# A language-model layer on one core: the 3-gram index by itself, the first expert product one body earlier, and POOL splitting the weights of experts 2 to 7

## The chip, the cores and the metric

One core of a Trainium2 chip runs the whole layer in one program. The engines are TensorE (PE, with its weight loads as PEld), VectorE (DVE), ScalarE (ACT), GpSimd (POOL) and SyncE (SP, which only starts DMAs here). The metric is the device time of one execution in microseconds (us).

## The reference, cut to what matters

There are 8 sequences of 256 bytes, 2048 tokens of width 128.

```python
# encode: for n in (3..8) hash of n bytes -> row of a table of 25000 x 128
idx = (sum(byte[t+j] * 256**j for j in range(n)) % 25000)
h = W_enc @ concat(byte_emb[byte], mean_n(ngram_emb[n][idx] * sigmoid(gate_n) / n)) + b_enc
# attention: x = layernorm(h); q, k, v = x@Wq, x@Wk, x@Wv
# causal linear attention with a Taylor map (1 + s + s*s/2); h = h + y @ Wo
# experts: x = layernorm(h); probs = softmax over tokens of (x @ Wr)
# per expert: the 1024 tokens with the largest probability are selected
out = h + sum_e prob[e] * selected[e] * (gelu(x@W1[e] + b1[e]) @ W2[e] + b2[e])
```

The kernel computes every expert on all 2048 tokens and weighs by zero where a token isn't selected. The products of the expert stage run in three parts (high x high, low x high, high x low), for which every operand is split into a high part, a rounded copy in the type fp32r, and a low part, the rest.

## The kernel before

**Start.** VectorE computes the hashes from the windows of 8 bytes (lines 627 to 658): it converts the windows to float (L628), copies the first byte (L630), sums byte by byte (L635) and then takes the remainder by steps of three operations (L645 to L649). Each operation waits for the one before. `HASH_GROUPS` has two groups: the indexes of the 3- and 4-grams first, then those of the 5- to 8-grams. POOL waits for `index_ready` and starts 96 gathers (L391 for sequence 0, L400 for the others), 12 for each sequence: six n-grams for each half of 128 tokens. A gather of one sequence goes to one of two buffers; from sequence 2 on POOL waits for `sums_mm` of the sequence two before. ACT rounds the weights of experts 0 and 1 (L514, L516), and VectorE takes their low parts (L735, L737) before the first sequence's rows have come.

**Bodies.** `steps` runs `front_only`, then `body(n)` for the sequences 0 to 7, then `tail_only`. All engines follow the same plan, each in its own fixed order. In body n PE makes the scores of sequence n in two halves, sums the gathered rows of sequence n+1 (L1043), turns and routes sequence n-2 (`transpose_x2`, `router`), finishes the attention of n-1 and projects n+1. `router(n)` waits until both copies and the low part (L784, `xlo_ready`) have been taken from the PSUM bank that it writes. The root of the second layernorm is ACT's square root up to `LATE` and POOL's power (L440) after it, so that ACT needn't change its table back from gelu's.

**Experts.** A unit is one expert on 1024 tokens: 16 units in the order `UNIT_ORDER`. A unit has four parts; part f has a product `hidden(u, f)` and a product `output(u, f)`, each of 6 matmuls over 512 columns. ACT applies gelu (`gelu`, L563), rounds (`high_hidden`, L571), VectorE takes the low part (`low_hidden`, L833), and PE may then run the output product (L1143 to L1145 are the lines of both). The first product is `hidden(0, 0)` in body 7. By `router(7)`, the last router, eight products have been issued: `hidden` (0,0) to (1,0) and `output` (0,0) to (0,2). The units 2 to 7 on VectorE also hold a search for each expert's threshold (L870 to L887). In the unit after the last one of expert e-2, ACT rounds the weights of expert e (`high_weights`, two operations) and POOL takes the low parts (L409, L413). SP loads the weights of expert e when `w2_split` has reached e-1.

**PSUM.** The eight banks are shared: scores use 4 to 7; hidden products alternate between 0-1 and 6-7, output products use 4-5, and the router writes in bank 2 (3 for the last sequence).

## Time and profile before

| | us |
|---|---|
| runs | 354.52, 354.0, 357.24 |
| median | 354.52 |
| profiled execution, own time | 356.11 |
| its span | 354.4 |
| busy: PE / DVE / ACT / POOL | 291.2 / 244.6 / 215.8 / 126.2 |

```profile
## 2 busy tenths in 40 slices
PE   0056967877778687788999999999999999999994
PEld 0054746656565465555777767877777787778772
DVE  5912352764847666556467888988687899898876
ACT  1203351544536344844799889888897887887770
POOL 6777777777777771001000113011040040400000
PEclk9997896999999999969999999999999999999998
```

Each digit is the busy share of 8.9 us in tenths; PEclk is the granted clock of TensorE in tenths of full speed. The first 15 slices are those of the gathers on POOL; from slice 20 on PE is busy throughout. Sections of the page that are quoted below have the form: line, engine, operation, output <- inputs, shapes, count.

### The profile page before, as it was taken

The page shows a single profiled execution, that of the slowest core. Times are in us where ns is not written, and L with a number is a line of the kernel's source. Part 1 is how long each engine was busy: PE and PEld are TensorE (multiplying, and loading weights), DVE is VectorE, ACT ScalarE, POOL GpSimd, SP SyncE. Part 2 cuts the span into 40 slices and gives each one's busy share as a digit, 9 for nine tenths or more (in the row PEclk, how much of TensorE's full clock was granted, in tenths as well). Part 3 has the DMA queues.
Part 4 walks back from the last instruction along what each step waited for, and adds up shares of the span by engine and source line. Part 5 has one row for each costly group of instructions (what it writes and reads, how often), then busy time and mean ns, then how long its engine had stood idle before and what let it go on. Part 6 is the DMA issues. An engine that isn't in the chain of part 4 may idle for free.

```text
span 354.4 us, 5040 instructions
## 1 busy us (share of the span) xinstructions
PE 291.2 (82%) x1781; PEld 226.4 (64%) x1781; DVE 244.6 (69%) x637; ACT 215.8 (61%) x286; POOL 126.2 (36%) x147
## 2 busy tenths in 40 slices
PE   0056967877778687788999999999999999999994
PEld 0054746656565465555777767877777787778772
DVE  5912352764847666556467888988687899898876
ACT  1203351544536344844799889888897887887770
POOL 6777777777777771001000113011040040400000
PEclk9997896999999999969999999999999999999998
DMA  6561211212212120000000012002565050300003
GB/s 124 172 156 52 54 52 52 54 45 54 55 52 54 52 54 2 2 2 0 0 2 0 1 59 61 0 2 61 216 264 179 0 237 0 118 3 0 2 22 96
DMA packets 13690, 21.35 MB, mean 60 GB/s; under 512 B 2849, under 2 KB 10018, under 8 KB 12578
## 3 DMA queue, kind: packets, MB, share of 16 engines
q1 hardware_dynamic: 10594, 14.74, 12.6%
q0 software_dynamic: 3072, 6.30, 7.0%
q8 instruction: 14, 0.23, 0.3%
q14 instruction: 10, 0.08, 0.1%
HBM read 19.92 MB, written 1.11 MB: 59 GB/s over the span
## 4 chain that ended last, share of the span: by engine, by line
PE 43%; POOL 27%; DVE 12%; issue 10%; ACT 5%; DMA 1%; ACTq 0%; DVEq 0%
POOL arena L400 23%; PE psum L1143 13%; PE psum L1145 12%; PE psum L1144 12%; DVE hid_lo L833 4%; POOL arena L391 4%; DVE hits L874 3%; ACT hid_hi L571 2%; ACT hid L563 1%; PE psum L1101 1%; DVE base L870 1%; DMA arena<-in_table,index 1%; PE psum L1124 1%; DVE acc L947 1%; DMA win_i<-in_windows 1%
## 5 line engine op out<-in xcount | busy, mean ns | idle before, releaser
L833 DVE TENSOR_TENSOR hid_lo<-hid,hid_hi 128x1024 fp32r<-128x1024 f32 x64 | 81.1, 1272 | 19.1 <-ACT hid_hi L571 18.6
L400 POOL DMA_INDIRECT arena<-in_table,index x84 | 82.5, 982 | 25.6 <-issue 25.6
L563 ACT ACTIVATE hid<-psum,b 128x1024 f32<-128x1024 f32 x64 | 71.2, 1113 | 30.1 <-PE psum L1145 29.7
L571 ACT ACTIVATE hid_hi<-hid 128x1024 fp32r<-128x1024 f32 x64 | 67.8, 1060 | 1.7
L1143 PE MATMUL psum<-hid_hi,w_hi 128*128 128x512 f32 x128 | 52.1, 407 | 3.9 <-DVE hid_lo L833 3.1
L409 POOL TENSOR_TENSOR w_lo<-w_in,w_hi 128x512 fp32r<-128x512 f32 x6 | 11.7, 1956 | 120.7 <-ACT w_hi L514 120.7
L1143 PE MATMUL psum<-x_hi,w_hi 128*128 128x512 f32 x128 | 51.7, 404 | 0.0
L1145 PE MATMUL psum<-x_lo,w_hi 128*128 128x512 f32 x128 | 50.4, 394 | 0.0
L1144 PE MATMUL psum<-x_hi,w_lo 128*128 128x512 f32 x128 | 50.3, 393 | 0.0
L1145 PE MATMUL psum<-hid_lo,w_hi 128*128 128x512 f32 x128 | 50.0, 391 | 0.0
L1144 PE MATMUL psum<-hid_hi,w_lo 128*128 128x512 f32 x128 | 50.0, 390 | 0.0
L1043 PE MATMUL psum<-arena 128*128 128x128 f32 x192 | 29.8, 309 | 24.2 <-DMA arena<-in_table,index 24.2
L1043 PEld LDWEIGHTS psum<-arena 128*128 128x128 f32 x192 | 26.0, 212 | 27.6 <-DMA arena<-in_table,index 17.3
L462 ACT ACTIVATE arena<-psum 128x768 f32<-128x768 f32 x32 | 25.1, 809 | 18.1 <-PE psum L1082 17.7
L1143 PEld LDWEIGHTS psum<-hid_hi,w_hi 128*128 128x128 f32 x128 | 24.0, 187 | 14.0 <-DVE hid_lo L833 5.9
L751 DVE SCALAR_TENSOR_TENSOR arena<-arena,tri 128x512 f32<-128x512 f32 x32 | 22.0, 688 | 12.2 <-ACT arena L462 12.2
L1145 PEld LDWEIGHTS psum<-x_lo,w_hi 128*128 128x128 f32 x128 | 24.3, 190 | 5.3
L1143 PEld LDWEIGHTS psum<-x_hi,w_hi 128*128 128x128 f32 x128 | 24.4, 191 | 5.1 <-issue 0.4
L1144 PEld LDWEIGHTS psum<-x_hi,w_lo 128*128 128x128 f32 x128 | 24.4, 190 | 4.7
L1145 PEld LDWEIGHTS psum<-hid_lo,w_hi 128*128 128x128 f32 x128 | 24.0, 188 | 5.2
L1144 PEld LDWEIGHTS psum<-hid_hi,w_lo 128*128 128x128 f32 x128 | 24.1, 188 | 4.2
L456 ACT ACTIVATE mean_t<-psum 128x256 f32<-128x256 f32 x8 | 3.1, 384 | 37.0 <-PE psum L1043 37.0
(169 smaller groups left out, 415.8 us busy)
## 6 DMA issues: line engine op xcount, KB each, us to landing
w_bc<-weights_scratch SPq DMA_DIRECT2D x8, 1024.0 KB, 5.6
w_in<-in_w SPq DMA_DIRECT2D x16, 256.0 KB, 3.2
arena<-in_table,index POOLq DMA_INDIRECT x96, 2.6
out<-w_bc SPq DMA_DIRECT2D x4, 256.0 KB, 2.3
w_bc<-in_x_flat SPq DMA_DIRECT2D x1, 512.0 KB, 5.7
win_i<-in_windows SPq DMA_DIRECT2D x1, 64.0 KB, 2.0
encb<-in_enc_byte_t SPq DMA_DIRECT2D x1, 64.0 KB
encn<-in_enc_ngram_t SPq DMA_DIRECT2D x1, 64.0 KB
```

The costliest lines, as they stand in the source:

```text
L391: nc.gpsimd.indirect_dma_start(rows[:, 0, a * NG + k, :], None, table, bass.IndirectOffsetOnAxis(ap=index[:, a, k:k + 1], axis=0))\
L400: nc.gpsimd.indirect_dma_start(rows[:, n % 2, a * NG + k, :], None, table, bass.IndirectOffsetOnAxis(ap=index[:, n * HALVES + a, k:k + 1], ...
L409: nc.gpsimd.tensor_tensor(w1_lo[:, par, :], w1_in[:, par, :], w1_hi[:, par, :].bitcast(F32), ALU.subtract)\
L462: nc.scalar.activation(probs[:, i, :, :], psum[:, 4 + 2 * (i % 2):6 + 2 * (i % 2), 0:3 * P], ACT.Square, bias=1.0, scale=0.25).then_inc(s[ ...
L563: nc.scalar.activation(hid[:, g % HID_SLOTS, :], ps_hid[g % 2], ACT.Gelu, bias=b1[:, UNIT_ORDER[u][0], f:f + 1]).then_inc(s["hid_ready"], 1)
L571: nc.scalar.activation(hid_hi[:, f, :], hid[:, g % HID_SLOTS, :], ACT.Copy)\
L751: V.scalar_tensor_tensor(out=d, in0=d, scalar=1.0, in1=tri[:].rearrange("p a q -> p (a q)").unsqueeze(1).to_broadcast([P, 2, 2 * P]), op0= ...
L833: V.tensor_tensor(hid_lo[:, f, :], hid[:, g % HID_SLOTS, :], hid_hi[:, f, :].bitcast(F32), ALU.subtract).then_inc(s["low_ready"], 1)
L1043: ins = mm(ps_sums[:, half(a)], rows[:, n % 2, a * NG + k, :], gate_diag[:, a, k, :], start=k == 0, stop=k == NG - 1)
L1143: mm(o, wh, xh, start=first, stop=False)
L1144: mm(o, wl, xh, start=False, stop=False)
L1145: return mm(o, wh, xl, start=False, stop=last)
```

## The change

Seven things are changed together.

1. `HASH_GROUPS` gets a group for the 3-gram alone. VectorE reads the integer windows directly (no conversion, no copy), the last remainder step has one wait less, and POOL has a helper `gather` with the order: sequence 0's 3-grams, its 4-grams, the first gather of sequence 1, and then the rest of sequence 0.
2. VectorE's `low_weights(0)` and `low_weights(1)` move from the start into bodies 6 and 7.
3. PSUM: hidden products use banks 4-5 and 0-1, output products 6-7, and the router writes in bank 0 for the sequences 0 to 4. With that, these routers no longer wait for the second copy and the low part; `output_project` and `transpose_x` get waits in their place.
4. `hidden(0, 0)`, its gelu and its rounding move from body 7 into body 6; the products after it move up, so that ten stand before `router(7)`, with `hidden(1, 1)` and `output(0, 3)`.
5. `LATE` goes from 6 to 5: POOL computes the root for sequence 5 too.
6. VectorE's and ACT's orders in body 7, in the tail and in unit 1 follow that; `low_hidden(0, 3)` comes after `tail_normalise(7)`.
7. POOL makes the high and the low part of the weights of experts 2 to 7 (`split_weights`); ACT no longer does.

```diff
-HASH_GROUPS = (((0, 2), (12, 0)), ((2, NG), (38, 25, 12, 0)))
+HASH_GROUPS = (((0, 1), (0,)), ((1, 2), (12, 0)), ((2, NG), (38, 25, 12, 0)))
-LATE = BATCH - 2
+LATE = BATCH - 3
...
-            return psum[0:EXPERTS, 3 if n == BATCH - 1 else 2, 0:SEQ]
+            return psum[0:EXPERTS, 0 if n < BATCH - 3 else 3 if n == BATCH - 1 else 2, 0:SEQ]
-        ps_hid = [... for pair in (0, 3)]
-        ps_out = psum[:, 4:6, :].rearrange("p b t -> p (b t)")
+        ps_hid = [... for pair in (2, 0)]
+        ps_out = psum[:, 6:8, :].rearrange("p b t -> p (b t)")
...
             for group, ((first, end), _) in enumerate(HASH_GROUPS):
+                if group == len(HASH_GROUPS) - 1:
+                    gather(1, 0, 0)
                 pool.wait_ge(s["index_ready"], group + 1)
...
-            def low_weights(e):
+            def split_weights(e):
                 par = e % 2
-                pool.wait_ge(s["whi_ready"], 2 * e + 1)
+                pool.wait_ge(w_landed[par], 32 * (e // 2 + 1))
+                pool.wait_ge(s["oe_mm"], (UNIT_ORDER.index((e - 2, PARTS - 1)) + 1) * FT)
+                nc.gpsimd.tensor_copy(w1_hi[:, par, :], w1_in[:, par, :]).then_inc(link.sem, 1)
+                pool.wait_ge(link.sem, link.next())
                 nc.gpsimd.tensor_tensor(w1_lo[:, par, :], ..., ALU.subtract).then_inc(s["w1_split"], 1)
-                pool.wait_ge(s["whi_ready"], 2 * e + 2)
+                nc.gpsimd.tensor_copy(w2_hi[:, par, :, :], w2_in[:, par, :, :]).then_inc(link.sem, 1)
+                pool.wait_ge(link.sem, link.next())
                 nc.gpsimd.tensor_tensor(w2_lo[:, par, :, :], ..., ALU.subtract).then_inc(s["w2_split"], 1)
...  ScalarE, body(n)
-                else:
-                    act.wait_ge(s["in_ffn"], 48)
-                    gelu(0, 0)
...
-                if n + 1 == BATCH:
-                    high_hidden(0, 0)
...
                 square(n, 3)
+                if n + 2 == BATCH:
+                    act.wait_ge(s["in_ffn"], 48)
+                    gelu(0, 0)
                 if n + 1 < BATCH:
                     xt_copy(n + 1)
...
                     qk_copies(n + 1)
+                    if n + 2 == BATCH:
+                        high_hidden(0, 0)
                 else:
                     gelu(0, 1)
+                    high_hidden(0, 1)
                 o_copy(n)
...  VectorE, the start
-            V.tensor_copy(win[:], win_i[:]).then_inc(link.sem, 1)
-            V.tensor_copy(hsum[:, 0, :], win[:, :, 0]).then_inc(link.sem, 1)
-                    V.scalar_tensor_tensor(out=hsum[:, j, :], in0=win[:, :, j], scalar=256.0 ** j,
+                    V.scalar_tensor_tensor(out=hsum[:, j, :], in0=win_i[:, :, j], scalar=256.0 ** j,
...
-                V.tensor_tensor(rem, rem, neg, ALU.add).then_inc(link.sem, 1)
-                dve.wait_ge(s["masks"], 1)
-                V.tensor_tensor(index[:, :, first:end], rem, row0[:, :, first:end], ALU.add)
+                if first == 0:
+                    dve.wait_ge(s["masks"], 1)
+                V.tensor_tensor(q, rem, row0[:, :, first:end], ALU.add).then_inc(link.sem, 1)
+                V.tensor_tensor(index[:, :, first:end], q, neg, ALU.add).then_inc(s["index_ready"], 1)
...  VectorE, body(n), after weigh(n, 1)
+                if n >= BATCH - 2:
+                    low_weights(n - (BATCH - 2))
...  TensorE
             def transpose_x(n):
+                if n >= 3:
+                    pe.wait_ge(s["log_ready"], n - 2)
             def scores(n, odd):
+                if n + 1 == BATCH and not odd:
+                    pe.wait_ge(s["hid_ready"], 1)
             def output_project(n):
-                if n:
+                if n > BATCH - 3:
                     pe.wait_ge(s["log_ready"], n)
+                elif n:
+                    pe.wait_ge(s["x2_ready"], 2 * n)
+                    pe.wait_ge(s["xlo_ready"], n)
             def router(n):
-                if n == BATCH - 1: ... x2_ready 2n+1, else x2_ready 2n+2 and xlo_ready n+1
+                pe.wait_ge(s["x2_ready"], 2 * n + 1)
+                if n < BATCH - 3:
+                    pe.wait_ge(s["sums_ready"], n + 4)
+                elif n < BATCH - 1:
+                    pe.wait_ge(s["x2_ready"], 2 * n + 2)
+                    pe.wait_ge(s["xlo_ready"], n + 1)
...  TensorE, body(n) and tail_only
+                    hidden(0, 1)          # body 7, after scores(7, 0)
-                    hidden(0, 0)          # body 7, after transpose_x2(5)
+                if n + 2 == BATCH:
+                    hidden(0, 0)          # body 6, before attend(6, 0)
-                    hidden(0, 1)          # body 7, before attend(7, 1)
+                    hidden(0, 2)
+                output(0, 0)              # first in the tail
-                hidden(0, 2)
+                hidden(0, 3)
-                output(0, 0)
+                output(0, 1)
-                hidden(0, 3)
-                output(0, 1)
                 hidden(1, 0)
                 output(0, 2)
+                transpose_x2(BATCH - 1)
+                hidden(1, 1)
+                output(0, 3)
                 router(BATCH - 1)
```

## Rows read from the trace of the kernel before

**Rows 1.** page, part 4: the chain that ended last, by line

```profile
POOL arena L400 23%; PE psum L1143 13%; PE psum L1145 12%; PE psum L1144 12%; DVE hid_lo L833 4%; POOL arena L391 4%; DVE hits L874 3%; ACT hid_hi L571 2%; ACT hid L563 1%; PE psum L1101 1%; DVE base L870 1%; DMA arena<-in_table,index 1%; PE psum L1124 1%; DVE acc L947 1%; DMA win_i<-in_windows 1%
```

**Rows 2.** groups of POOL: line, engine, operation, count | busy us, mean ns | idle

```profile
L400 POOL DMA_INDIRECT arena<-in_table,index x84 | 82.5, 982 | 25.6 <-issue 25.6
...
L413 POOL TENSOR_TENSOR w_lo<-w_in,w_hi 128x512 fp32r<-128x512 f32 x6 | 10.7, 1787 | 0.0
...
L434 POOL CAST same_bf<-same 128x128 bf16<-128x128 f32 x1 | 0.3, 291 | 0.1
```

**Rows 3.** timeline, 130 to 141 us (start us, duration us, engine, line, operation)

```profile
130.28 0.69 DVE L751 SCALAR_TENSOR_TENSOR arena<-arena,tri 128x512 f32<-128x512 f32 x1 [1.27 <-ACT arena L462]
130.59 1.20 POOL L400 DMA_INDIRECT arena<-in_table,index  x1 [0.30 <-issue]
...
133.41 0.71 PE L1043 MATMUL psum<-arena 128*128 128x128 f32 x4 [1.62 <-DMA arena<-in_table,index]
...
137.02 0.41 DVE L784 TENSOR_TENSOR x_lo<-psum,x_hi 128x256 fp32r<-128x256 f32 x1
...
137.58 0.59 PE L1139 MATMUL psum<-xn_t,wr 128*8 128x256 f32 x2 [0.96 <-DVE x_lo L784]
...
140.85 0.39 ACT L473 ACTIVATE xn_t<-psum 128x256 f32<-128x256 f32 x1 [1.19 <-PE psum L1060]
```

**Rows 4.** waits of PE from 171 us on: total us, times, longest

```profile
PE psum L1143 <- DVE hid_lo L833: 3.1, 5, 0.9
```

**Rows 5.** stretches: busy us (x instructions) of PE, PEld, DVE, ACT, POOL; PEclk; DMA

```profile
151.00:157.00 6.00, 5.43 (x31) 3.55 (x34) 3.83 (x13) 1.30 (x4) 0.73 (x1) 0.50 0.01 3
278.00:289.00 11.00, 10.89 (x48) 8.60 (x47) 10.03 (x8) 9.41 (x10) 4.36 (x2) 1.00 0.35 144
```

**Rows 6.** timeline, start to 12 us

```profile
2.83 0.23 DVE L628 CAST win<-win_i 128x128 f32<-128x128 int32 x1 [2.83 <-DMA win_i<-in_windows]
...
3.42 0.61 DVE L635 SCALAR_TENSOR_TENSOR hsum<-win,hsum 128x16 f32<-128x16 f32 x3
...
3.96 0.13 POOL L384 IOTA byte_row<- 64x1 f32 x1
...
5.83 0.19 DVE L657 TENSOR_TENSOR index<-hrem,row 128x32 int32<-128x32 f32 x1
...
6.32 1.21 POOL L391 DMA_INDIRECT arena<-in_table,index  x1 [2.23 <-DVE index L657]
...
10.86 0.22 DVE L657 TENSOR_TENSOR index<-hrem,row 128x64 int32<-128x64 f32 x1
```

**Rows 7.** timeline, 16 to 20 us, weights of experts 0 and 1

```profile
16.62 0.67 DVE L735 TENSOR_TENSOR w_lo<-w_in,w_hi 128x512 fp32r<-128x512 f32 x1
16.89 3.03 POOL L391 DMA_INDIRECT arena<-in_table,index  x1 [0.30 <-issue]
...
18.42 0.67 DVE L737 TENSOR_TENSOR w_lo<-w_in,w_hi 128x512 fp32r<-128x512 f32 x1
...
20.23 0.94 POOL L391 DMA_INDIRECT arena<-in_table,index  x1 [0.31 <-issue]
```

**Rows 8.** timeline, 146 to 172 us, last body and tail

```profile
146.36 1.28 ACT L563 ACT_TABLE_LOAD   x1 [0.20 <-PE psum L1145]
...
147.65 1.11 ACT L563 ACTIVATE hid<-psum,b 128x1024 f32<-128x1024 f32 x1
...
149.92 0.59 PE L1139 MATMUL psum<-xn_t,wr 128*8 128x256 f32 x2 [2.34 <-DVE x_lo L784]
...
155.87 0.73 POOL L440 TENSOR_TENSOR rstd<-vareps,neg_half 128x2 f32<-128x2 f32 x1 [21.88 <-DVE vareps L704]
...
165.73 1.60 POOL L440 TENSOR_TENSOR rstd<-vareps,neg_half 128x2 f32<-128x2 f32 x1 [9.13 <-DVE vareps L704]
...
171.13 0.60 PE L1139 MATMUL psum<-xn_t,wr 128*8 128x256 f32 x2
```

**Rows 9.** timeline, 202 us, VectorE beside POOL's work on the weights of expert 2

```profile
202.64 1.27 DVE L870 TENSOR_TENSOR base<-marks,cand 128x8 int32<-128x8 int32 x1
```

More of the change, by code:

```diff
@@ L385, in _, with gather @@
                            allow_small_or_imprecise_dtypes=True).then_inc(s["masks"], 1)
+            def gather(n, row_group, k):
+                a = ROW_GROUPS[row_group][0]
+                nc.gpsimd.indirect_dma_start(
+                    rows[:, n % 2, a * NG + k, :], None, table,
+                    bass.IndirectOffsetOnAxis(ap=index[:, n * HALVES + a, k:k + 1], axis=0))\
+                    .then_inc(rows_landed[n % 2][row_group], 16)
             for group, ((first, end), _) in enumerate(HASH_GROUPS):
+                if group == len(HASH_GROUPS) - 1:
+                    gather(1, 0, 0)
                 pool.wait_ge(s["index_ready"], group + 1)
@@ L390, in _ @@
                     for k in range(max(first, low), min(end, high)):
-                        nc.gpsimd.indirect_dma_start(
-                            rows[:, 0, a * NG + k, :], None, table,
-                            bass.IndirectOffsetOnAxis(ap=index[:, a, k:k + 1], axis=0))\
-                            .then_inc(rows_landed[0][row_group], 16)
+                        gather(0, row_group, k)
             for n in range(1, BATCH):
@@ L442, in _ @@
             for e in range(2, EXPERTS):
-                low_weights(e)
+                split_weights(e)
         @block.scalar
@@ L581, in tail_only @@
             def tail_only():
-                high_hidden(0, 1)
+                gelu(0, 2)
                 x2_copies(BATCH - 2)
+                high_hidden(0, 2)
                 yt_copy(BATCH - 1)
-                gelu(0, 2)
                 log_copy(BATCH - 2)
-                high_hidden(0, 2)
                 gelu(0, 3)
+                high_hidden(0, 3)
+                gelu(1, 0)
                 x2_copies(BATCH - 1)
-                high_hidden(0, 3)
+                high_hidden(1, 0)
+                gelu(1, 1)
                 log_copy(BATCH - 1)
+                high_hidden(1, 1)
             def key_exp():
@@ L601, in _ @@
                 high_weights(e)
+                high_weights_2(e)
             steps(front_only, body, tail_only)
             for u in range(1, UNITS):
-                gelu(u, 0)
-                high_hidden(u, 0)
-                gelu(u, 1)
+                if u > 1:
+                    gelu(u, 0)
+                    high_hidden(u, 0)
+                    gelu(u, 1)
                 if u <= HELD_UNITS:
                     hold(u - 1)
-                high_hidden(u, 1)
-                for e in range(2, EXPERTS):
-                    if UNIT_ORDER[u - 1] == (e - 2, PARTS - 1):
-                        high_weights(e)
+                if u > 1:
+                    high_hidden(u, 1)
                 gelu(u, 2)
@@ L651, in _ @@
                     h = rem
-                V.tensor_scalar(neg, rem, 0.0, float(VOCAB), ALU.is_lt, ALU.mult).then_inc(link.sem, 1)
+                V.tensor_scalar(neg, rem, 0.0, float(VOCAB), ALU.is_lt, ALU.mult)
+                if first == 0:
+                    dve.wait_ge(s["masks"], 1)
+                V.tensor_tensor(q, rem, row0[:, :, first:end], ALU.add).then_inc(link.sem, 1)
                 dve.wait_ge(link.sem, link.next())
-                V.tensor_tensor(rem, rem, neg, ALU.add).then_inc(link.sem, 1)
-                dve.wait_ge(link.sem, link.next())
-                dve.wait_ge(s["masks"], 1)
-                V.tensor_tensor(index[:, :, first:end], rem, row0[:, :, first:end], ALU.add)\
-                    .then_inc(s["index_ready"], 1)
+                V.tensor_tensor(index[:, :, first:end], q, neg, ALU.add).then_inc(s["index_ready"], 1)
             dve.wait_ge(s["gate_exp"], 1)
@@ L793, in front_only @@
                 onehots(0)
-                low_weights(0)
-                low_weights(1)
                 chain = Chain("front_chain")
@@ L1292, in _ @@
                     sum_counts(step - 1)
-                hidden(u, 1)
-                output(u - 1, 3)
+                if u > 1:
+                    hidden(u, 1)
+                    output(u - 1, 3)
+                hidden(u, 2)
                 if u == 1:
                     keys()
-                hidden(u, 2)
                 if FIRST_SEARCH <= u < TIES_UNIT:
```

42 lines of the change are left out of this document (20 added, 22 removed).

## The prediction

> **What bounds the kernel now.** I read the chain of waits first: 27% of it is POOL's gathers, and most of the rest is TensorE's products [rows 1]. The reader sees two regimes. Up to about 131 us the gathers run one behind the other: a mean of 0.982 us each, where an undisturbed one takes about 0.945, and 25.6 us of gaps over 84, 0.30 each [rows 2]. So a gather is 1.25 us. TensorE waits 1.62 us for the last two of them [rows 3], and what is saved ahead of that point is saved in full. From about 171 us TensorE is never idle except for VectorE's low parts, 3.1 us in all [rows 4]; a product of six matmuls takes 11.0 / 48 x 6 = 1.375 us [rows 5]. So a product that is done before that point is 1.375 us off the end. Between them lies a stretch in which all engines wait for each other; there I walked the new order by hand.
>
> **The change part by part, against the profiled execution.**
>
> *The first index.* Windows have landed at 2.83; the conversion and the copy take until 3.42, then 11 chained steps lead to the index at 5.83, 0.22 each, and the gather starts 0.49 after that start [rows 6]. After: 2 sums and 3 remainder steps, 2.83 + 5 x 0.22 = 3.93. The next two don't wait for each other, but the masks are ready only at about 4.1 (the iota ends at 4.09); 4.15 and one more step: 4.37, first gather at 4.86 instead of 6.32. That is 1.46 us earlier. The 4-gram index then needs one sum, six remainder steps and two more, to about 6.5; it is wanted after two gathers at 7.6, so it is hidden. The index of the other four took 10.86 - 5.83 = 5.03 us [rows 6]; after 6.3 that is 11.2, and POOL can go on at 11.7. Five gathers keep it busy from 4.86 until 4.86 + 0.27 (the first is longer, 1.21) + 5 x 1.25 = 11.4. So 0.3 is given back. Net: **-1.15**, between -0.9 (integer input slower by a few steps) and -1.46.
>
> *Sequence 0's rows* are complete one gather later in the queue (1.25), but the stream has slack against the bodies (1.62 in body 6), and sequence 0 gains more than that by this section and the next. I cost it at nothing.
>
> *Low weights out of the gather stream.* Four two-input operations of 0.67, the first at 16.62 and the last from 18.42 to 19.09; the gather that started at 16.89 took 3.03 and ended 0.83 after the last of them, while its follower took 0.94 [rows 7]. The reader sees a gather that stands until VectorE has finished. A gain of 3.03 - 0.95 = **-2.08**. The same operations in body 6 come after `weigh(6, 1)`, near 131 us in the old clock; the last gather starts at 130.59 [rows 3] and has then begun, so no gather is left to be held: zero, at worst +1.3 (two of them against one gather). In the Trainium skill, "SBUF — State Buffer", section "Who interferes with whom", a `tensor_tensor` takes only the read side of the pair that VectorE and GpSimd share, and descriptor generation is said (inferred) to need the write side; by that the gather wouldn't have stood, and this term would be 0 and not -2.08. The row speaks against it.
>
> *Other collisions.* The mask of 0.69 at 130.28 made the gather at 130.59 take 1.20 [rows 3]; over the 84 gathers the excess is 82.5 - 84 x 0.945 = 3.1 us [rows 2]. The bodies get shorter by some 0.6 us after the router, so masks fall elsewhere among the gathers. Between nothing of this excess and twice it: -3.1 to +3.1, and I take **+0.4**, since the old places look fairly lucky.
>
> *Body 6.* `router(4)` waited 0.96 for the low part [rows 3]; now it goes at once. That pays for part of `hidden(0, 0)` (1.375), which stands before `attend(6, 0)`: about even there. But ACT has gelu with its table load before `xt_copy(7)`: the product ends at about 139.2, plus 1.28 and 1.11 [rows 8], so the copy starts at 141.6 and not at 140.85 [rows 3]: +0.7 for the projection and all after it. `high_hidden(0, 0)` then delays the first squares of body 7 to +1.0.
>
> *Body 7.* The table load, gelu and rounding have gone from ACT's order between its squares, where they stood at 146.36 [rows 8], but VectorE has `low_weights(1)`, 2 x 0.67 less the overlap, before `divide(6)` and the low part for which `router(5)` waited 2.34 us until 149.92 [rows 8]. I walk it to 150.85, +0.93. TensorE is then as idle as before (2.4 us against 2.3), and the half clock that follows (PEclk 0.50 from 151 to 157 us [rows 5]) comes as before.
>
> *Tail.* `output(0, 0)` fills part of the wait for `o_copy(7)`; `output_project(7)` comes at +1.05. POOL's power took 0.73 alone but 1.60 beside `low_hidden(0, 3)` [rows 8], which now comes after it: -0.87. So `transpose_x2(7)` and `router(7)` stand at about +0.1 against 171.13 [rows 8], with ten products done rather than eight: 0.1 - 2 x 1.375 = **-2.65**. Bounds: -3.3 if `xt_copy(7)` isn't late, -0.5 if what is now +1 at `router(5)` stays.
>
> *Root of sequence 5 on POOL:* POOL is free after its last gather; 0.73 [rows 8] instead of a root and a reciprocal on the two others, +0.3 in front of `values(7)`, which has more slack than that: nothing. If the cover is gone it costs 0.3.
>
> *DMAs.* SP loads experts 2 and 3 when `w2_split` reaches 1 and 2, now after 131 us instead of at 18. They are wanted from 200 us on: nothing. They no longer run beside the first gathers, nothing either, since those wait for POOL.
>
> *POOL makes both parts.* Four operations for each of six experts where there were two. No row shows a copy of 512 columns on POOL. From below a cast of 128 columns, 0.29 [rows 2]; from above the subtraction of 512, 1.79 [rows 2]. I take 0.7, as it is nearer the cast in kind. POOL starts at the end of the last output product instead of after ACT, so the low parts are not later than today. What it costs lies on VectorE: an operation on eight columns took 1.27 beside L409 [rows 9], where one on 32 takes 0.19 [rows 6], some 1.1 lost. In the search that loss is part of the 3.1 us of TensorE's waits [rows 4]. One more such collision in some of the six experts, less what ACT's relief brings: **+0.7** in all, between -3.1 (all these waits go) and the slow rival's price. ACT's own relief I cost at nothing, since TensorE waits for VectorE there.
>
> *Sum:* -1.15 - 2.08 + 0.4 - 2.65 + 0.7 = -4.8 on 356.11, so 351.3 for that execution. It was 1.6 above the median of the three runs, 354.52; against the median: **349.7**.
>
> **The rivals.**
>
> *The half clock stays away.* If the denser order keeps TensorE at full clock after body 7, 5.43 us of work at PEclk 0.50 [rows 5] becomes half, -2.7: 347.0. For it: more products in front. Against: my walk leaves the same idle stretch. 0.14.
>
> *Another half-clock stretch, or the walk comes out late.* Waits of body 7 that I set at +0.9 grow, or the clock stays down for twice as long: +2.7, 352.4. For it: ACT and VectorE orders in body 7 are both tight. 0.17.
>
> *The low weights never held the gather.* By the port rule named above another cause held it, which would remain: -2.08 falls away and the time is 351.8. Against it stands that the end of the gather follows the end of the last subtraction by 0.83. 0.05.
>
> *Slower: POOL and VectorE block each other.* In the experts' units each POOL operation holds VectorE's two-input operations. If a copy holds it like a subtraction, two more operations cost 2 x 1.1 = 2.2 us per expert. VectorE has 11.00 - 10.03 = 0.97 us free per unit [rows 5]; what goes beyond is TensorE's, and with POOL held in turn it may be 1.5 per expert. Six times that is +9 against the -5.5 of the rest: 358.0. It decides from about 0.9 us per expert on. For it: [rows 9]. Against: most of VectorE's work in the search has one input. The Trainium skill, same page and section, says that the second to issue blocks fully until the first is done, which [rows 9] show for one operation; whether for copies no row here shows. 0.12.
>
> **How the numbers follow.** My forecast has 0.52, with a spread of about 1.8 us from the collision term and the tail. One per cent is 3.5 us, and a measurement of this kernel can hardly tell less from no change. Faster by more than that is below 351.0: three quarters of the forecast (0.39), all of the clock rival, a few hundredths of the others, 0.58. Slower by over 1%, above 358.1: half of the last rival and a little, 0.08. Between: 0.34. The range goes from 346.8 (the clock rival) to 353.4 (the late walk and one bound of the collisions), and leaves out the slow rival and the edges.
>
> **What would show it.** The first gather at about 4.9 us, one short wait of POOL before the gathers of the 5- to 8-grams, and no gather above 2 us; if the long one is still there beside other work, the second term is wrong. The last gather about 3 us earlier. In body 6 the gap between `router(4)` and the scores gone and `xt_copy(7)` behind a table load. `router(7)` with ten products before it, some 3 us earlier than 171.1. TensorE's waits for L833 in the expert stage: 3.1 us becoming 3 to 5 bears out the last term, above 8 would be the slow rival.

## The result and the profile after

| | before | after |
|---|---|---|
| median of 20 runs each | 355.37 | 352.71 |
| lowest to highest | 352.76 to 357.24 | 350.61 to 356.39 |
| profiled execution, own time (span) | 356.11 (354.4) | 352.33 (350.6) |
| busy PE / DVE / ACT / POOL | 291.2 / 244.6 / 215.8 / 126.2 | 293.3 / 246.6 / 209.3 / 134.4 |

The ratio of after to before is 0.9929, with a 95% interval of 0.9902 to 0.9956: 2.5 us faster, where the sum had 4.8. The median is 352.71, where the forecast was 349.7. The ratio leaves out three executions of the kernel after (355.99 to 356.39) that count as slow. The two profiled executions differ by 3.8. Before's lies 0.7 above its median and after's 0.4 below its own, which is the 1.1 between the two figures.

The timeline of the kernel after, from the start to the router of sequence 5 (start us, duration us, engine, line, operation, in brackets the idle time before and what ended it):

```profile
4.86 1.21 POOL L388 DMA_INDIRECT arena<-in_table,index  x1 [0.78 <-DVE index L669]
...
11.37 0.94 POOL L388 DMA_INDIRECT arena<-in_table,index  x1 [0.30 <-DVE index L669]
...
16.44 0.94 POOL L388 DMA_INDIRECT arena<-in_table,index  x1 [0.30 <-issue]
...
126.82 1.22 POOL L388 DMA_INDIRECT arena<-in_table,index  x1 [0.30 <-issue]
...
127.86 0.33 SPq L316 DMA_DIRECT2D w_in<-in_w  x1
...
130.48 1.22 PE L1054 MATMUL psum<-arena 128*128 128x128 f32 x4 [2.52 <-DMA arena<-in_table,index]
...
136.11 0.60 PE L1158 MATMUL psum<-xn_t,wr 128*8 128x256 f32 x2
...
150.31 0.59 PE L1158 MATMUL psum<-xn_t,wr 128*8 128x256 f32 x2 [2.32 <-DVE x_lo L795]
```

The first gather starts at 4.86 instead of 6.32 [rows 6], and the one that stood for 3.03 us [rows 7] is gone. The last gather starts at 126.82 instead of 130.59 [rows 3], 3.77 earlier. (The file of the kernel after is longer, so its line numbers are others: L388 is the gather.) But PE sums its rows 2.44 us after the gather's end, not 1.62, so that only 2.93 arrive (133.41 to 130.48). `router(4)` now follows the scores at once; `router(5)` still waits 2.3 us.

The groups of POOL (line, engine, operation, count | busy us, mean ns | idle before):

```profile
L388 POOL DMA_INDIRECT arena<-in_table,index x96 | 94.2, 982 | 29.7 <-issue 28.6
...
L421 POOL TENSOR_TENSOR w_lo<-w_in,w_hi 128x512 fp32r<-128x512 f32 x6 | 12.9, 2146 | 0.5
L416 POOL TENSOR_TENSOR w_lo<-w_in,w_hi 128x512 fp32r<-128x512 f32 x6 | 7.8, 1293 | 0.5
L419 POOL CAST w_hi<-w_in 128x512 fp32r<-128x512 f32 x6 | 6.7, 1110 | 0.0
L414 POOL CAST w_hi<-w_in 128x512 fp32r<-128x512 f32 x6 | 6.0, 1006 | 108.3 <-PE psum L1164 108.3
```

Two operations per expert (L409 and L413 before, L416 and L421 after) have become four, 33.4 us busy in all.

The experts' stage starts with the search for the thresholds of three experts. I take it from the first to the tenth count on PE. The stretches of before and of after (stretch, length, busy us of PE, PEld, DVE, ACT, POOL; PEclk; DMA):

```profile
189.26:244.06 54.80, 52.86 (x233) 41.20 (x232) 47.84 (x190) 47.94 (x49) 9.43 (x6) 1.00 0.10 30
```
```profile
182.88:240.80 57.92, 53.87 (x232) 40.95 (x232) 51.39 (x190) 45.76 (x43) 15.90 (x12) 1.00 0.10 28
```

The same products and the same 190 operations of VectorE take 3.1 us longer. VectorE is busy 3.6 us more with them, and PE's waits for `hid_lo` within the stretch grow from 1.9 to 4.0. So the account of the profiled pair, each a difference of two times in the traces, is:

| reached | before | after | gained so far |
|---|---|---|---|
| start of the last gather | 130.59 | 126.82 | 3.77 |
| PE sums the last rows | 133.41 | 130.48 | 2.93 |
| `router(7)` (eight, ten products before it) | 171.13 | 168.03 | 3.10 |
| first count | 189.26 | 182.88 | 6.38 |
| tenth count | 244.06 | 240.80 | 3.26 |
| end of the span | 354.4 | 350.6 | 3.8 |

Half of what has been gained is lost in the search, where only part 7 of the change does anything. How it is lost stands in the timeline of after, 193 to 202 us, expert 2:

```profile
192.68 1.22 DVE L844 TENSOR_TENSOR hid_lo<-hid,hid_hi 128x1024 fp32r<-128x1024 f32 x1
...
193.06 1.31 POOL L414 CAST w_hi<-w_in 128x512 fp32r<-128x512 f32 x1 [28.84 <-PE psum L1164]
...
194.45 1.30 POOL L416 TENSOR_TENSOR w_lo<-w_in,w_hi 128x512 fp32r<-128x512 f32 x1
...
194.74 1.03 DVE L898 TENSOR_TENSOR cand<-base,digit_at 128x8 int32<-128x8 int32 x1
...
195.69 0.61 POOL L419 CAST w_hi<-w_in 128x512 fp32r<-128x512 f32 x1
195.80 1.58 DVE L844 TENSOR_TENSOR hid_lo<-hid,hid_hi 128x1024 fp32r<-128x1024 f32 x1
...
196.38 2.14 POOL L421 TENSOR_TENSOR w_lo<-w_in,w_hi 128x512 fp32r<-128x512 f32 x1
...
197.30 1.24 DVE L881 TENSOR_TENSOR base<-marks,cand 128x8 int32<-128x8 int32 x1
...
201.61 0.50 PE L1162 MATMUL psum<-hid_hi,w_hi 128*128 128x512 f32 x1 [1.16 <-DVE hid_lo L844]
...
203.74 0.17 DVE L898 TENSOR_TENSOR cand<-base,digit_at 128x8 int32<-128x8 int32 x1
```

POOL's four operations stand from 193.06 to 198.52, beside operations of VectorE that read two tiles in SBUF. The first copy starts while a `hid_lo` runs, and takes 1.31 instead of 0.61. `cand` takes 1.03 and `base` 1.24; at the next digit (203.74 and 203.94), with POOL idle, each takes 0.17. `hid_lo` takes 1.58 instead of 1.22. The counts (L885, one input) take the 0.33 to 0.34 each that they take elsewhere. They end at 200.34, the low part behind them is late, and PE waits 1.16 us for it. This is the blocking of [rows 9], twice per search expert instead of once.

The Trainium skill ("SBUF — State Buffer", section "Who interferes with whom") says that two-input operations of VectorE and POOL's reads of SBUF shut each other out for a whole operation, and that one-input operations outside the two-port modes don't take part. These rows agree with both.

### The profile page after: what moved, and what is told of

Same layout as the page of the kernel before. It is cut to its first block, busy times and chain, and to the rows that moved or that the text cites. A ratio compares the mean times of both kernels' runs of the same rounds, so it can differ in the third digit from the quotient of the medians.

```text
span 350.6 us, 5047 instructions
## 1 busy us (share of the span) xinstructions
PE 293.3 (84%) x1781; PEld 228.3 (65%) x1781; DVE 246.6 (70%) x640; ACT 209.3 (60%) x273; POOL 134.4 (38%) x160
## 4 chain that ended last, share of the span: by engine, by line
PE 48%; POOL 27%; DVE 11%; issue 10%; DMA 2%; ACT 1%; ACTq 0%
POOL arena L388 27%; PE psum L1162 15%; PE psum L1164 14%; PE psum L1163 14%; DVE hid_lo L844 3%; DVE hits L885 2%; DMA arena<-in_table,index 1%; DVE base L881 1%; DVE cand L898 1%; PE psum L1158 1%; ACT hid_hi L583 1%; DMA win_i<-in_windows 1%; PE psum L1116 0%; DVE acc L958 0%; PE psum L1307 0%
## 5 line engine op out<-in xcount | busy, mean ns | idle before, releaser
L388 POOL DMA_INDIRECT arena<-in_table,index x96 | 94.2, 982 | 29.7 <-issue 28.6
L844 DVE TENSOR_TENSOR hid_lo<-hid,hid_hi 128x1024 fp32r<-128x1024 f32 x64 | 83.7, 1313 | 16.0 <-ACT hid_hi L583 15.5
L414 POOL CAST w_hi<-w_in 128x512 fp32r<-128x512 f32 x6 | 6.0, 1006 | 108.3 <-PE psum L1164 108.3
L464 ACT ACTIVATE mean_t<-psum 128x256 f32<-128x256 f32 x8 | 3.1, 384 | 35.4 <-PE psum L1054 35.4
```

The costliest lines, as they stand in the source:

```text
L388: nc.gpsimd.indirect_dma_start(rows[:, n % 2, a * NG + k, :], None, table, bass.IndirectOffsetOnAxis(ap=index[:, n * HALVES + a, k:k + 1], ...
L414: nc.gpsimd.tensor_copy(w1_hi[:, par, :], w1_in[:, par, :]).then_inc(link.sem, 1)
L844: V.tensor_tensor(hid_lo[:, f, :], hid[:, g % HID_SLOTS, :], hid_hi[:, f, :].bitcast(F32), ALU.subtract).then_inc(s["low_ready"], 1)
```

## The experiments

The first theory: part 7 costs 2.5 us and not 0.7, and all other parts together give what was forecast. Its rivals are these: the index or the low weights give less than forecast, or the loads that SP now starts at 128 us hold up the last gathers. (The expectations call this theory 1; theory 2 is that of the half clock, theory 3 that of the masks.) Ratios are to before, with their 95% interval; "the search" is always from the first to the tenth count. The median of before was 355.82 beside e1, e2, e3 and e5, 354.66 beside e4, e6, e7 and e8, and 356.42 beside e9, e10 and e11, so times of different groups are not to be set against each other.

**Part 7 undone** (`e1_act_highs`): the kernel after, with ACT rounding again.

```diff
+ACT_HIGHS = range(2, EXPERTS)
...      split_weights(e) on POOL
+                if e in ACT_HIGHS:
+                    pool.wait_ge(s["whi_ready"], 2 * e + 1)
+                else:      (wait for landing and tile, tensor_copy to w1_hi, as in after)
...      the same for w2; ScalarE, body of unit u
+                for e in ACT_HIGHS:
+                    if UNIT_ORDER[u - 1] == (e - 2, PARTS - 1):
+                        high_weights(e)
+                        high_weights_2(e)
```

> The changed kernel with its seventh part undone: ScalarE rounds the weights of experts 2 to 7 again and POOL makes only the low parts. Theory 1 (POOL's two further operations per expert hold VectorE's two-input operations in the search): the stretch from the first to the last count of the search was 54.8 us before and 57.9 after; it goes back to 54.8, about 1.0 us for each of experts 2, 3 and 4, while TensorE's wait at expert 5 returns from 0.29 to 0.87. Net about 2.5 us faster than the changed kernel, some 5 us faster than the kernel before (ratio about 0.986). Rival (the shortfall is in the transition or in the clock and POOL's casts are free): the stretch stays at 57.9 and the time equals the changed kernel's, ratio 0.993.

Measured: 350.63 us, ratio 0.986 (0.9819 to 0.9902), 5.0 us below before, where the sum without its last term had 5.5. The search took 54.84 us, before's 54.80. By the difference of the two ratios part 7 cost some 2.4 us of the change; their intervals leave between about 1 and 4. The profiled execution of e1 is the slowest of its six, 354.15: TensorE's clock was at half in body 6 (0.50 from 132 to 138 us) and again in body 7 (0.50 from 152 to 158), and `router(7)` stood at 172.42 in it. The length of the search is the same with or without that.

**Part 7 alone** (`e5_pool_alone`): before, with `low_weights` of POOL replaced by `split_weights`, and ACT's two roundings gone.

```diff
-            def low_weights(e):
+            def split_weights(e):
-                pool.wait_ge(s["whi_ready"], 2 * e + 1)
+                pool.wait_ge(w_landed[par], 32 * (e // 2 + 1))
+                pool.wait_ge(s["oe_mm"], (UNIT_ORDER.index((e - 2, PARTS - 1)) + 1) * FT)
+                nc.gpsimd.tensor_copy(w1_hi[:, par, :], w1_in[:, par, :]).then_inc(link.sem, 1)
...      the rest of split_weights as in after; ScalarE, body of unit u
-                for e in range(2, EXPERTS):
-                    if UNIT_ORDER[u - 1] == (e - 2, PARTS - 1):
-                        high_weights(e)
```

> The kernel before with only the seventh part of the change: POOL makes both parts of the weights of experts 2 to 7. Theory 1: 2.5 us slower than before, ratio about 1.007, the counts of the search 57.9 us apart instead of 54.8. Rival (POOL's casts are free, or ScalarE's relief pays for them): within 0.5 us of before.

Measured: 358.51 us, ratio 1.0081 (1.0055 to 1.0107), so 2.9 us slower by itself. Its stretch is that of after within 0.1 in every column:

```profile
187.62:245.56 57.94, 53.87 (x233) 40.96 (x233) 51.43 (x190) 45.75 (x43) 15.94 (x12) 1.00 0.09 28
```

Undone and alone give the same price within the noise, 2.4 and 2.9 us, where the sum had 0.7.

**The index alone** (`e3_index_alone`): before, with part 1 of the change only.

> The kernel before with only the first part: the 3-gram index by itself, hashes from the integer windows, the first gather of sequence 1 moved up. Theory: first gather at 4.86 instead of 6.32, the gather that stood for 3.03 us still stands; last gather 1.4 us earlier and the end as much, ratio 0.996. Rival (the later bodies or another collision eat it): the end within 0.5 us of before.

Measured: 353.42 us, ratio 0.9944 (0.9909 to 0.9979), 2.0 us faster; first gather at 4.86. Its POOL timeline at the long gather:

```profile
16.46 3.30 POOL L389 DMA_INDIRECT arena<-in_table,index  x1 [0.30 <-issue]
```

The wait for the third index ends at 11.38 here, 11.37 in after (above), and is the gap of 0.30 that stands before every gather: nothing was given back, and the whole 1.46 stayed at this place. The long gather is still there, moved with the stream. At the other end the expectation missed: the last gather starts at 129.78, only 0.8 earlier than before and not 1.4, since the 96 gathers took 97.1 us in this execution for 96.5.

**The low weights moved** (`e4_low_weights_moved`): before, with part 2 only.

```diff
-                low_weights(0)
-                low_weights(1)
...      VectorE, body(n), after weigh(n, 1)
+                if n >= BATCH - 2:
+                    low_weights(n - (BATCH - 2))
```

> The kernel before with only the second part: the low weights of experts 0 and 1 on VectorE move from the start into bodies 6 and 7. Theory: no gather of 3.03 us any more, the last gather 2.1 us earlier, of which about 1 is lost again, since expert 2's weights are then loaded beside the last gathers and low_weights(1) stands before divide(6) in body 7: about 1 us faster, ratio 0.997. Rival of the prediction (the port rule: such subtractions can't hold a gather): the long gather stays, time as before or slower by the 1.3 us in body 7.

Measured: 352.54 us, ratio 0.9948 (0.991 to 0.9987), 1.8 us faster, where about 1 was expected. Its POOL timeline at the same place:

```profile
15.36 1.12 POOL L391 DMA_INDIRECT arena<-in_table,index  x1 [0.30 <-issue]
```

No gather stands any more: the long one is there with the subtractions (3.03 and 3.30) and gone without them. SP's loads of experts 2 and 3 hang on the subtractions and moved with them, so these two runs alone don't part the two. But in before the first of these loads starts at 17.92, when an undisturbed gather from 16.89 would have ended (17.83), and beside the last gather a load makes no difference: it took 1.31 with one in e1 and 1.30 without in e2. So it was the subtractions. The sentence of the Trainium skill that I had weighed ("SBUF — State Buffer", "Who interferes with whom": a `tensor_tensor` doesn't hold descriptor generation, said there to be inferred) doesn't hold for these fp32 subtractions.

The last gather shows the same thing, smaller. In after the two subtractions for expert 0 start at 126.56 and 127.15, and the gather of 126.82 takes 1.22, in e1, e2 and e6 to e9 1.30 or 1.31; in e11, where they come 1.9 us after the gather, it takes 0.95. The prediction had said that this gather would have begun before them. It costs 0.3. This gather ends 0.81 after the first of the subtractions and not after the last; why the one at the start waited for all four is open.

The profiled execution of e4 has PEclk 1.00 from 130 to 166 us, no half clock at all. Its first count comes at 184.29, 5.0 earlier than in before. Part 2 can't be given credit for all of that.

**The loads of experts 2 and 3** (`e2_loads_wait`): after, with SP's load of expert 2 held until PE has summed the last rows.

```diff
+                if e == 2:
+                    sp.wait_ge(s["sums_mm"], BATCH)
```

> The changed kernel, but SP starts the load of expert 2's weights only when the rows of sequence 7 have been summed. Theory: the loads that the moved low weights now release at about 128 us run beside the last gathers; from the end of the last gather on POOL to TensorE's last sum it took 2.44 us after and 1.62 before. With the wait it goes back to about 1.6, and the kernel is 0.8 us faster than the changed one. Rival (the landing varies by itself, or the half clock of TensorE hides it): no change, 2.4 us again.

The last gather starts at 128.18 and takes 1.30. PE's sum behind it, in the timeline:

```profile
131.19 0.71 PE L1056 MATMUL psum<-arena 128*128 128x128 f32 x4 [1.88 <-DMA arena<-in_table,index]
```

From the gather's end (129.48) to the sum it is 1.71, against 2.44 in after and 1.62 before. Of the other kernels only e1 starts a load before the last gather has ended (at 129.68), and it has 2.27; e3 to e11 have 1.56 to 1.71. So the load beside the last gathers costs 0.6 to 0.8 at this place. In the time it can't be told: 352.29 us, ratio 0.9906 (0.9874 to 0.9938), inside after's interval. 0.8 us had been expected.

**Both of them** (`e6_act_loads`): e1 and e2 together.

> The changed kernel with ScalarE rounding the weights again (as e1_act_highs) and with SP's load of expert 2 behind the last sum of rows (as e2_loads_wait). Theory: e1 has ratio 0.986, the load costs up to 0.8 us more: 0.984 to 0.986. Rival (the load's share was only how the executions fell): 0.986.

Measured: 350.0 us, ratio 0.9863 (0.9813 to 0.9913), the same as e1. Its gap at the last gather is 1.60. What was saved there can't be seen in the times of all runs, whose intervals are 1.5 us and more to each side.

**POOL rounds only after the search** (`e7_mixed`): e6 with `ACT_HIGHS = range(2, 5)`, so that POOL makes both parts for experts 5 to 7.

> As e6_act_loads, but ScalarE rounds the weights of experts 2 to 4 only, in whose units VectorE searches, and POOL makes both parts for experts 5 to 7. Theory 1 (POOL's operations cost where VectorE has the search, and not after it): counts of the search 54.8 us apart, TensorE's wait at expert 5 0.29 us instead of 0.87, 0.5 us faster than e6. Rival (POOL's casts cost in every unit): slower than e6 by 1 us or more.

Measured: 349.81 us, ratio 0.9857 (0.9805 to 0.9908). The search takes 54.89 as in e6 (54.88), and PE's waits for `hid_lo` from 171 us on are 2.3 instead of 2.8. After the search POOL's copies cost nothing that the times show; the 0.5 us expected from them is within the noise. The second of each pair still takes 1.6 us beside a low part of VectorE, and that low part 1.95 instead of 1.22; but these units have no search, and PE waits for a low part only once in them, 0.3 us.

**Is it how many, or where?** (`e9_late_pool`): after with e2's wait, and POOL's four operations started only when ACT has made `high_hidden(u, 1)`, one part later in the unit.

```diff
                 pool.wait_ge(s["oe_mm"], (UNIT_ORDER.index((e - 2, PARTS - 1)) + 1) * FT)
+                pool.wait_ge(s["hi_ready"], (UNIT_ORDER.index((e - 2, PARTS - 1)) + 1) * FT + 2)
```

> The changed kernel with the load of expert 2 behind the last sum; POOL makes both parts, but starts only behind high_hidden(u, 1), where ScalarE had its two operations before. Theory 1a (the number of POOL's operations that read SBUF is what holds VectorE): counts of the search 57 to 58 us apart as after, time as e2_loads_wait (ratio 0.991). Theory 1b (it is where they fall: started earlier they meet the two-input operations around the digit): 55 us apart and a ratio of 0.986.

Measured: 349.11 us, ratio 0.979 (0.9769 to 0.9812). POOL does exactly what it does in after, and the search takes 52.88, 5 us less than in after and 1.9 less than before. Both go further than theory 1b had said (55 us and 0.986). Not all of it stays: from the tenth count to the end of the span e9 takes 111.0 us, after 109.8. Its timeline and its stretch:

```profile
196.42 1.23 DVE L847 TENSOR_TENSOR hid_lo<-hid,hid_hi 128x1024 fp32r<-128x1024 f32 x1 [0.21 <-ACT hid_hi L586]
196.48 1.64 POOL L417 CAST w_hi<-w_in 128x512 fp32r<-128x512 f32 x1 [30.94 <-ACT hid_hi L586]
197.56 0.57 DVE L884 TENSOR_TENSOR base<-marks,cand 128x8 int32<-128x8 int32 x1
...
198.20 1.30 POOL L419 TENSOR_TENSOR w_lo<-w_in,w_hi 128x512 fp32r<-128x512 f32 x1
...
199.93 3.45 DVE L847 TENSOR_TENSOR hid_lo<-hid,hid_hi 128x1024 fp32r<-128x1024 f32 x2
```
```profile
184.20:237.08 52.88, 52.81 (x233) 41.23 (x233) 48.22 (x190) 44.98 (x43) 16.98 (x12) 1.00 0.08 21
```

Two of the four operations now stand beside the counts, which still take 0.33 each. `base` is held for 0.4 only. The last subtraction still meets two low parts (3.45 for two instead of 2.35), but these are no longer the late ones.

**Each operation in its place** (`e11_gated`): e7, where POOL's low parts of experts 2 to 4 wait for VectorE's `base` operation, behind which the one-input counts begin (for the last, for `ties`).

```diff
+                    pool.wait_ge(s["base_ready"], {2: 4, 3: 6, 4: 10}[e])     # before w1's low part
...
+                    if e < 4:
+                        pool.wait_ge(s["base_ready"], {2: 5, 3: 7}[e])        # before w2's
+                    else:
+                        pool.wait_ge(s["ties"], 1)
...      VectorE, base
-                                ALU.bitwise_or)
+                                ALU.bitwise_or).then_inc(s["base_ready"], 1)
```

> As e7_mixed, and POOL starts the low parts of the weights of experts 2 to 4 only when VectorE has done the two-input operation in front of a row of counts, which read one input. Theory 1: POOL's 1.3 us then lie beside the 1.9 us of counts, nobody is held: the operation base of 1.27 us takes 0.17, TensorE's three waits of 0.65 go, counts of the search about 52.5 us apart instead of 54.8, 2 us faster than e7, ratio about 0.980. Rival (the waits come from the order of the search itself): 54.8 us apart, or the low parts come late for expert 2 and TensorE waits for them instead, time as e7 or slower.

Measured: 346.40 us, ratio 0.9716 (0.9696 to 0.9736), the fastest kernel of this study, 10 us below before on the same chip (356.42). That is more than expected (a search of about 52.5 us and a ratio of 0.980). The search is 2.9 us shorter than e7's, and the spans of the two profiled executions lie 3.2 apart (348.5 and 345.3). The two ratios lie 5.0 us apart; no stretch of the traces shows the 2 us more, and before itself stood 1.8 higher beside e11 than beside e7. Its timeline and its stretch:

```profile
195.64 1.23 DVE L862 TENSOR_TENSOR hid_lo<-hid,hid_hi 128x1024 fp32r<-128x1024 f32 x1 [0.21 <-ACT hid_hi L597]
196.78 0.16 DVE L899 TENSOR_TENSOR base<-marks,cand 128x8 int32<-128x8 int32 x1
...
197.09 1.31 POOL L423 TENSOR_TENSOR w_lo<-w_in,w_hi 128x512 fp32r<-128x512 f32 x1 [32.36 <-DVE base L899]
...
198.72 1.22 DVE L862 TENSOR_TENSOR hid_lo<-hid,hid_hi 128x1024 fp32r<-128x1024 f32 x1
```
```profile
183.40:235.37 51.97, 51.97 (x233) 41.42 (x232) 44.23 (x190) 47.02 (x48) 6.49 (x5) 1.00 0.08 21
```

PE has no wait for `hid_lo` in the search, and its busy time equals the stretch. VectorE does its 190 operations in 44.23 us, 7.2 less than in after. (POOL shows five of its six low parts in this stretch; the sixth, behind `ties`, comes after the tenth count.) One number orders the four kernels, the time from the start of the second `hid_lo` of the unit to the start of the low part behind the seven counts: 4.54 in after (195.80 to 200.34), 3.51 in e9 (196.42 to 199.93), 3.08 in e11 (195.64 to 198.72). For before it is 4.20, by these rows of its timeline:

```profile
201.50 1.23 DVE L833 TENSOR_TENSOR hid_lo<-hid,hid_hi 128x1024 fp32r<-128x1024 f32 x1 [0.21 <-ACT hid_hi L571]
...
205.70 2.35 DVE L833 TENSOR_TENSOR hid_lo<-hid,hid_hi 128x1024 fp32r<-128x1024 f32 x2
```

The searches stand in the same order: 57.92, 54.80, 52.88 and 51.97 us. So before itself already paid 2.8 us for the place of POOL's work; e6 and e7, which have the other parts of the change and before's division of the work, show the same 54.9.

**The masks and the gathers** (`e10_no_mask`): e6, where the operation that masks the scores reads one tile in SBUF and adds 1.0; the causal mask is left out of the computation.

```diff
-                V.scalar_tensor_tensor(
-                    out=d, in0=d, scalar=1.0,
-                    in1=tri[:].rearrange(...).unsqueeze(1).to_broadcast([P, 2, 2 * P]),
-                    op0=ALU.add, op1=ALU.mult).then_inc(s["p_ready"], 1)
+                V.tensor_scalar(d, d, 1.0, None, ALU.add).then_inc(s["p_ready"], 1)
```

> As e6_act_loads, but VectorE's weighing of the scores only adds 1 and leaves the causal mask out, so that it reads one input from SBUF and not two; the output is another. Theory 3 (a gather that starts while VectorE reads two inputs waits for its end, and these are the masks): the excess of the 96 gathers over 0.945 us each, 5.8 us before, 3.4 to 5.4 in the changed kernels, falls below 1.5, of which 0.3 are the first gather's; the last gather 2 to 3 us earlier than in e6. Rival (the excess has another source, the DMAs' own): it stays at 3 to 5 us.

The gathers of e6 and of e10:

```profile
L391 POOL DMA_INDIRECT arena<-in_table,index x96 | 95.2, 992 | 29.7 <-issue 28.7 <-DVE index L682 1.1
```
```profile
L391 POOL DMA_INDIRECT arena<-in_table,index x96 | 93.4, 973 | 29.7 <-issue 28.6 <-DVE index L682 1.1
```

The gathers take 1.8 us less, and the last one starts 1.5 earlier (126.21 for 127.73); one run gave 348.17 us. These are single executions: the eight kernels whose code is the same up to there (after, e1, e2, e6 to e9 and e11) have 94.2 to 96.0 us, and e10 lies 0.8 below the lowest of them. So the sign is supported and the size is rough. Over 0.945 per gather, 96 x 0.945 = 90.7, 2.7 us remain. I had expected below 1.5 there. The timeline of e10 shows what stands beside the remaining long gathers. The longest but one:

```profile
87.42 1.57 POOL L391 DMA_INDIRECT arena<-in_table,index  x1 [0.30 <-issue]
```

Beside it VectorE makes the four additions of the scores (L775 and L777) at 87.71, 88.05, 88.25 and 88.58, of 0.42 and 0.29 us in turn. The last ends at 88.87 and the gather 0.12 after it, at 88.99. But for the first gather of all, the other four of 1.17 us or more, at 41.42, 46.89, 59.60 and 103.06, stand beside such additions too. They read one tile in SBUF, so the replacement of the masks very likely holds gathers too, and reading one tile alone is not what makes an operation harmless. No run here takes the additions away.

**Filling PE's wait** (`e8_filled`): e6 with four matmuls into an unused bank while PE waits for the last gathers.

```diff
+                    if group == 2 and n in (BATCH - 1,):
+                        pe.wait_ge(s["v_ready"], n)
+                        fill(4)
```

> As e6_act_loads, with four matmuls more whose result nobody reads, in the wait of TensorE for the last two gathers of sequence 7. The output is not touched. Theory 2 (the shorter bodies leave TensorE idle before the last rows, its granted clock falls to half for the six us behind them, and this is on the path): no half clock from 131 to 137 us, first scores of body 6 come 2.3 us after the last sum and not 4.1, some 1.5 us faster than e6 with a smaller spread. Rival (the half clock comes at random times and a filler only moves it): time as e6, half clock elsewhere in bodies 6 and 7.

The stretches of after, of e6 and of e8:

```profile
132.00:137.00 5.00, 5.00 (x33) 3.92 (x31) 2.42 (x10) 1.47 (x4) 0.00 (x0) 0.61 0.00 0
150.00:156.00 6.00, 5.13 (x48) 3.22 (x49) 4.71 (x14) 3.94 (x6) 0.70 (x1) 1.00 0.29 90
```
```profile
132.00:138.00 6.00, 5.86 (x44) 4.42 (x43) 3.88 (x15) 3.04 (x8) 0.00 (x0) 0.83 0.31 87
150.00:156.00 6.00, 5.43 (x41) 3.68 (x44) 3.55 (x12) 3.51 (x5) 0.70 (x1) 0.72 0.20 60
```
```profile
132.00:138.00 6.00, 5.86 (x56) 3.88 (x55) 4.99 (x18) 3.83 (x8) 0.00 (x0) 1.00 0.32 90
144.00:150.00 6.00, 3.19 (x27) 1.59 (x25) 5.61 (x13) 2.59 (x7) 0.00 (x0) 0.79 0.34 89
150.00:156.00 6.00, 5.93 (x44) 4.01 (x45) 3.21 (x12) 2.95 (x4) 0.70 (x1) 0.64 0.01 3
```

In after the half clock (1.2 of 2.4 GHz, PEclk 0.50 from 130 to 134 us) came in body 6, behind the long wait for the last gathers, and body 7, where before had it [rows 5], ran at 1.00. The four matmuls kept the clock at 1.00 from 132 to 138 us, and it fell in body 7 instead: 0.79 and 0.64, where e6 had 1.00 and 0.72. The time is that of e6, 350.13 us, ratio 0.9863 (0.981 to 0.9916). The half clock was moved, not removed.

## Why the prediction was wrong, point by point

**The first index: mechanism right, a little small.** 4.86 as walked. I gave back 0.3 for the third index, and the trace shows no wait beyond the usual gap: 1.46, not 1.15. How much of it reaches the last gather depends on the collisions in between (0.8 in e3).

**The low weights: mechanism right.** -2.08 forecast at the gather; the part alone gave 1.8 in all, with 0.5 to 3.2 inside its interval and no half clock in its profiled execution, so its size at the end isn't pinned down. The rival that something else held the gather is refuted by e3 and e4 and the rows beside them. Its side remark, that the last gather would have begun before the moved subtractions, was wrong by 0.3 us.

**Other collisions: set at +0.4, of no fixed sign.** All 96 gathers took 82.5 + 14.0 = 96.5 us before and 94.2 after, 2.3 less; 2.08 of it is the long one, so 0.2 gained here. But the same sum is 96.0 in e1, whose code is after's up to there, and 95.2 in e6. So this term varies by 1.8 us from execution to execution, and a value for it with one decimal meant nothing. e10 suggests that the masks make some 1.8 of e6's 4.5.

**Missed: the load beside the last gathers.** "They are wanted from 200 us on: nothing" looked at who needs the load and not at what it runs beside. It costs 0.6 to 0.8 at the last sum (e1 and after against all others), which happens to cancel what the first and third terms gave too little: 2.93 at that point against 2.83 in the sum. The times don't show it.

**Bodies 6, 7 and the tail: near, with luck in it.** `router(7)` stands 37.55 us after the last sum with ten products, 37.72 before with eight. I had walked +0.1 and it is -0.17, although the half clock came one body earlier than I wrote. From `router(7)` to the first count it is 14.85 us where before has 18.13, so 3.28 came where two products of 1.375 were reckoned, 0.5 more. -2.65 forecast, -3.45 in the profiled pair. But the stretch from the last sum to `router(7)` varies with the half clock: 36.7 in e2, 38.2 in e6 and 40.3 in e1, with the same order of work as after, and 35.4 in e4, with before's order but for part 2. That -0.17 came out near +0.1 is in part that each of the two profiled executions has about one stretch of half clock.

**POOL makes both parts: the failed step.** Forecast +0.7; e1 and e5 give +2.4 and +2.9. Three things in it were wrong. The copy's price, 0.7, was nearly right for one left alone (0.61) but not for one beside two-input work (1.3 to 1.6). "One more such collision in some of the six experts" counted operations per expert, while the cost falls at three experts only, those whose weights are made beside the search, 1.04 each, and at expert 5 it even gains (PE's wait went from 0.87 to 0.29). And "POOL starts at the end of the last output product, so the low parts are not later" asked only whether the result comes in time. What counted is that the four operations then stand on `cand`, on a low part and on `base`, all ahead of the low part that PE waits for. The slow rival had this mechanism right, with "from about 0.9 us per expert" as its point; at the search experts it was reached. Its price of 1.5 for all six wasn't.

The sign I gave for this term misled too. PE's waits for L833 were to be "3 to 5" if the term held. They were 4.3 and the term was still off by 2: the total hides 2.1 more in the search behind 0.9 less outside it (0.28 ahead of the first count, 0.58 at expert 5), and the search lost another 1.0 that the profile puts under PE's busy time (53.87 us for 52.86), part of it in the first products behind the waits (0.50 instead of 0.39).

Forecast and account in the profiled pair: -2.83 against -2.93 up to the last sum, -2.65 against -3.45 up to the first count, +0.7 against +3.12 - 0.54 = +2.58 for the rest. That is -4.8 against -3.8. A further 1.1 is the place of the two profiled executions against their medians, of which the sum allowed for the first alone. It allowed 1.6 for it, by the three runs of before that it had, where the median of twenty gives 0.7. That puts the forecast time another 0.9 too low. The range held the time, and the chances leaned to "faster" where the ratio stayed within 1%.

## What to carry to other kernels

Price an operation on POOL by what VectorE does beside it. Beside this kernel's counts it was free for both (0.34 and 1.30 us); beside two-input operations each cost the other up to a whole operation, and the short one lost most (0.17 became 1.24). Whether other one-input operations are as harmless was not tried on POOL's copies and subtractions, and beside gathers they were not (e10). So ask first where in the other engine's order it falls, and only then how long it takes: with the roundings back on ACT the search went from 57.9 to 54.9 us (e7), and gates on VectorE's own progress, with POOL's low parts left in place, took it on to 52.0 (e11). Starting all four operations one part later gave 52.9 (e9). A moved load is to be priced by what it runs beside when it starts, even if its data is wanted 70 us later.

## What the hardware showed that was not expected

- An operation of VectorE on eight columns takes 0.17 us alone and 1.03 to 1.27 beside POOL's work on 512 columns: six to seven times as long.
- A copy of 128x512 from fp32 to fp32r on POOL takes 0.61 us alone, mostly 1.28 to 1.64 when held; the subtraction of that size 1.29 alone and up to 2.28 when held.
- The landing of a gather's last rows takes 2.3 to 2.4 us after its end beside a 512 KB load, and 1.6 to 1.7 without one.
- A gather takes 1.57 us instead of 0.945 beside additions of VectorE that read one tile in SBUF (e10).
- Matmuls put into PE's wait kept the clock at 1.00 in body 6 and it fell in body 7; the total didn't change.
